# One request for both root norms, query and key parts read from the bank, and new orders of all engines in a two-layer kernel on eight cores

**Profiler page.** One profiled execution on the slowest core, in us unless ns is written; L12 is line 12 of the kernel. 1 busy time (PEld: TensorE's weight loads), 2 busy tenths in 40 slices (PEclk: granted clock), 3 DMA queues, 4 the chain that ended last, 5 costly groups with the idle time before them and its releaser, 6 DMA issues.

```text
span 259.1 us, 4966 instructions; the slowest of 8 cores (257.0 to 259.1 us)
## 1 busy us (share of the span) xinstructions
PE 224.6 (87%) x1760; PEld 157.5 (61%) x1760; DVE 166.5 (64%) x436; ACT 168.0 (65%) x299; POOL 54.9 (21%) x86
## 2 busy tenths in 40 slices
PE   0668887898599978989998999999989799989994
PEld 0346233343235635865565899899857588767983
DVE  4694778785979598747869884442764634674123
ACT  3346617366931824998877469581787897999730
...
DMA packets 8617, 14.95 MB, mean 58 GB/s; under 512 B 1010, under 2 KB 1914, under 8 KB 8594
## 3 DMA queue, kind: packets, MB, share of 16 engines
...
## 4 chain that ended last, share of the span: by engine, by line
PE 62%; DVE 14%; ACT 14%; issue 6%; POOL 2%; DMA 1%; DVEq 0%; ACTq 0%; POOLq 0%
PE ps L830 14%; PE ps L797 10%; PE ps L736 7%; PE ps L801 6%; PE ps L632 5%; DVE maxq L1275 4%; ACT ssm L963 4%; PE ps L635 3%; PE ps L714 2%; PE ps L674 2%; POOL probs_all L1128 2%; PE ps L702 2%; PE ps L563 2%; ACT L955 1%; PE ps L571 1%
## 5 line engine op out<-in xcount | busy, mean ns | idle before, releaser
L830 PE MATMUL ps<-w2s,mid 128*128 128x128 f32 x384 | 52.5, 282 | 0.1
L830 PEld LDWEIGHTS ps<-w2s,mid 128*128 128x128 f32 x384 | 47.7, 194 | 4.5 <-issue 2.1
L1011 ACT ACTIVATE mid<-ps,rest 128x256 f32<-128x256 f32 x64 | 27.8, 476 | 26.9 <-PE ps L797 24.6
L797 PE MATMUL ps<-h2T,w1s 128*128 128x256 f32 x128 | 35.2, 410 | 0.8 <-DVE maxq L1275 0.6
L1154 POOL TENSOR_TENSOR ssm<-ssm 128x512 f32<-128x512 f32 x16 | 20.3, 1268 | 58.7 <-DVE ssm L1383 58.7
L1275 DVE TENSOR_REDUCE maxq<-ps 128x2 f32<-128x256 f32 (+3 forms) x32 | 25.0, 819 | 9.4 <-PE ps L674 9.4
L797 PEld LDWEIGHTS ps<-h2T,w1s 128*128 128x128 f32 x128 | 23.8, 200 | 6.0 <-issue 2.1
L1440 DVE SCALAR_TENSOR_TENSOR acc<-ps,wts,acc 128x128 f32<-128x128 f32 x46 | 14.6, 347 | 16.8 <-PE ps L830 16.4
L1282 DVE CUSTOM_DVE_ANT_0 ssm<-ps,bias_kT 128x256 f32<-128x256 f32 (+1 forms) x32 | 16.2, 555 | 9.1 <-PE ps L681 9.0
L955 ACT ACTIVATE probs_all<-ps 128x768 f32<-128x768 f32 (+1 forms) x24 | 20.2, 883 | 2.8 <-PE ps L702 1.9
L736 PE MATMUL ps<-probs_all,v_mem 128*32 128x128 f32 (+1 forms) x384 | 21.6, 360 | 0.2
...
## 6 DMA issues: line engine op xcount, KB each, us to landing
...
```

The source lines that it names most:

```text
L797: ins = nc.tensor.matmul(ps[:, bank, 0:HW], w1s[:, e, tile(n % FT)], h2T[:, half(a)], start=True, stop=True)
L830: ins = nc.tensor.matmul(ps[:, out_bank(l, a, e), tile(i)], mid[:, m + P * i:m + P * (i + 1)], w2s[:, e, ft, :], start=(ft == 0 and i == 0 ...
L1011: nc.scalar.activation(mid[:, m:m + HW], ps[:, bank, 0:HW], ACT.Gelu, bias=b1c[:, n:n + 1], scale=1.0).then_inc(mid_ready[0], 1)
```

**Old kernel.**

| what | before |
|---|---|
| median of three runs | 260.52 us (260.46 to 260.97) |
| the profiled execution's own time | 261.01 us |
| its span on the slowest core | 259.1 us (257.0 to 259.1 on the eight) |
| TensorE busy | 224.6 us (87%) |
| DVE busy | 166.5 us (64%) |
| ScalarE busy | 168.0 us (65%) |
| GpSimd busy | 54.9 us (21%) |
| chain that ended last, by engine | PE 62%, DVE 14%, ACT 14%, issue 6% |

**Computes.**

```python
x = L0_attn_x                                   # (4, 512, 128)
xn = layernorm(x)
s = selective_scan(xn)                          # 16 states: delta, B, C from xn @ Wx.T, then @ Wout.T
#   block_fwd: h = ln(xn, g1, b1); causal attention of 16 heads of 8; a = o @ Wo + bo + xn;
#   h2 = ln(a, g2, b2); moe of 8 experts 128 -> 512 -> 128, weights of the top 2, gelu; moe + a
x = x + s * silu(block_fwd(xn))
xn = layernorm(x)
#   sparse_attn: keys at 68 offsets back, pos_bias by offset, softmax, out * sigmoid(gate) @ Wout
s = sparse_attn(xn)
x = x + s * silu(moe(xn))                       # 8 experts 128 -> 512 -> 128, top 2, gelu
```

**Patch.** The four engines' lists are new (SP's is kept). The reciprocal roots of layer 0's first two norms come from one GpSimd operation on eight columns. The first part of the queries and keys is written from PSUM straight into bfloat16, and the rest is formed against PSUM; DVE, not GpSimd, now takes the first part off the keys; the scale of the scores sits in the query weights and bias. `bc` is split into five steps, `bias:1` into four, and `delta` waits for the second of the five. Of the lists the diff shows ScalarE's whole and pieces of the others.

```diff
@@ orders: PE
-        turnx:0 bvec bc turnhh qk:0,0 projv:0,0 qk:0,1 delta stack:0,0,0 stack:0,0,1 stack:0,0,2 stack:0,0,3
-        stack:0,0,4 stack:0,0,5 stack:0,0,6 stack:0,0,7 max:0,0 max:0,1 max:0,2 max:0,3 max:0,4 max:0,5 max:0,6
...
-        mm2:0,1,22 mm1:0,1,30 mm2:0,1,23 mm2:0,1,24 mm2:0,1,25 mm2:0,1,26 mm2:0,1,27 mm2:0,1,28 mm2:0,1,29
-        mm2:0,1,30 mm1:0,1,31 qk:1,0 mm2:0,1,31 gate:0 mm1:1,0,0 mm1:1,0,1 mm1:1,0,2 stack:1,0,0 stack:1,0,1
...
-        mm2:1,0,26 mm2:1,0,27 mm2:1,0,28 mm2:1,0,29 mm2:1,0,30 mm2:1,0,31 pv:1,3 max:1,11 out:1,0,3 tp:8 mm2:1,1,0
-        mm2:1,1,1 mm2:1,1,2 mm2:1,1,3 mm2:1,1,4 max:1,12 mm2:1,1,5 mm2:1,1,6 tp:9 mm2:1,1,7 max:1,13 flatT:1,0 tp:10
-        max:1,14 attout:1,0 tp:11 max:1,15 projv:1,1 tp:12 tp:13 pv:1,4 out:1,1,0 pv:1,5 tp:14 out:1,1,1 pv:1,6
...
+        bvec turnhh turnx:0 qk:0,0 bc projv:0,0 qk:0,1 stack:0,0,0 delta stack:0,0,1 max:0,0 stack:0,0,2 stack:0,0,3
+        stB:0 max:0,1 max:0,2 stC:0 max:0,3 turn:0,0,0 stack:0,0,4 stack:0,0,5 unit:0,0 stack:0,0,6 stack:0,0,7
...
+        stack:1,0,1 mm2:0,1,24 mm2:0,1,25 max:1,0 mm2:0,1,26 max:1,1 mm2:0,1,27 mm2:0,1,28 mm2:0,1,29 mm2:0,1,30
+        mm2:0,1,31 tp:0 tp:1 projv:1,0 mm1:1,0,0 pv:1,0 mm1:1,0,1 mm1:1,0,2 mm1:1,0,3 mm1:1,0,4 mm1:1,0,5 turnx:1,1
...
+        mm2:1,1,22 mm2:1,1,23 tp:9 out:1,0,3 max:1,12 mm2:1,1,24 mm2:1,1,25 mm2:1,1,26 flatT:1,0 mm2:1,1,27
+        mm2:1,1,28 mm2:1,1,29 mm2:1,1,30 mm2:1,1,31 tp:10 attout:1,0 tp:11 pv:1,4 max:1,13 tp:12 out:1,1,0 pv:1,5
+        max:1,14 max:1,15 out:1,1,1 tp:13 tp:14 pv:1,6 tp:15 out:1,1,2 pv:1,7 out:1,1,3 flatT:1,1 attout:1,1
@@ orders: ACT, whole
-        pads rates turnx:0 turnhh qk:0,0 kmid:0,0 qk:0,1 stack:0,0,0 stack:0,0,1 stack:0,0,2 stack:0,0,3 stack:0,0,4
-        stack:0,0,5 stack:0,0,6 stack:0,0,7 kmid:0,1 delta stack:0,1,0 stack:0,1,1 stack:0,1,2 stack:0,1,3 unit:0,0
-        unit:0,1 unit:0,2 unit:0,3 osb:0,0,0 osb:0,0,1 bias:1 unit:0,4 unit:0,5 unit:0,6 stack:0,1,4 unit:0,7
-        stack:0,1,5 osb:0,0,2 dA:0 unit:0,8 osb:0,0,3 dA:1 dA:2 dA:3 stack:0,1,6 flatT:0,0 bias:3 unit:0,9 unit:0,10
-        unit:0,11 dA:4 dA:5 osb:0,1,0 dA:6 turnh:0 dA:7 rexp:0,0 stack:0,1,7 mm1:0,0,0 mm1:0,0,1 dA:8 mm1:0,0,2
-        mm1:0,0,3 mm1:0,0,4 mm1:0,0,5 mm1:0,0,6 wT:0 mm1:0,0,7 dA:9 mm1:0,0,8 mm1:0,0,9 mm1:0,0,10 mm1:0,0,11
-        mm1:0,0,12 mm1:0,0,13 mm1:0,0,14 mm1:0,0,15 mm1:0,0,16 mm1:0,0,17 unit:0,12 dA:10 unit:0,13 mm1:0,0,18
-        mm1:0,0,19 mm1:0,0,20 unit:0,14 unit:0,15 dA:11 unit:0,16 unit:0,17 unit:0,18 unit:0,19 osb:0,1,1 dA:12
-        unit:0,20 unit:0,21 unit:0,22 unit:0,23 dA:13 osb:0,1,2 dA:14 mm1:0,0,21 osb:0,1,3 mm1:0,0,22 mm1:0,0,23
-        dA:15 flatT:0,1 mm1:0,0,24 mm1:0,0,25 mm1:0,0,26 mm1:0,0,27 mm1:0,0,28 mm1:0,0,29 mm1:0,0,30 mm1:0,0,31
-        turnh:1 mm1:0,1,0 mm1:0,1,1 mm1:0,1,2 mm1:0,1,3 mm1:0,1,4 mm1:0,1,5 upd:0,0 sout mm1:0,1,6 mm1:0,1,7
-        mm1:0,1,8 mm1:0,1,9 mm1:0,1,10 mm1:0,1,11 mm1:0,1,12 mm1:0,1,13 mm1:0,1,14 mm1:0,1,15 rexp:0,1 turnx:1,0
-        mm1:0,1,16 mm1:0,1,17 mm1:0,1,18 mm1:0,1,19 wT:1 mm1:0,1,20 mm1:0,1,21 mm1:0,1,22 mm1:0,1,23 mm1:0,1,24
-        rexp:1,0 mm1:0,1,25 mm1:0,1,26 mm1:0,1,27 mm1:0,1,28 mm1:0,1,29 mm1:0,1,30 mm1:0,1,31 qk:1,0 gate:0 kmid:1,0
-        upd:0,1 mm1:1,0,0 mm1:1,0,1 stack:1,0,0 stack:1,0,1 stack:1,0,2 mm1:1,0,2 stack:1,0,3 stack:1,0,4 exp1:0
-        exp1:1 exp1:2 tp:0 exp1:3 tp:1 tp:2 osb:1,0,0 turnx:1,1 tp:3 stack:1,0,5 stack:1,0,6 osb:1,0,1 stack:1,0,7
-        gate:1 exp1:4 exp1:5 exp1:6 tp:4 exp1:7 tp:5 tp:6 tp:7 rexp:1,1 qk:1,1 mm1:1,0,3 osb:1,0,2 kmid:1,1
-        mm1:1,0,4 mm1:1,0,5 mm1:1,0,6 stack:1,1,0 stack:1,1,1 stack:1,1,2 stack:1,1,3 stack:1,1,4 stack:1,1,5
-        stack:1,1,6 stack:1,1,7 mm1:1,0,7 exp1:8 exp1:9 mm1:1,1,0 mm1:1,1,1 osb:1,0,3 exp1:10 tp:8 exp1:11 tp:9
-        exp1:12 tp:10 exp1:13 tp:11 exp1:14 exp1:15 upd:1,0 osb:1,1,0 tp:12 tp:13 osb:1,1,1 tp:14 osb:1,1,2 tp:15
-        mm1:1,1,2 mm1:1,1,3 mm1:1,1,4 mm1:1,1,5 mm1:1,1,6 mm1:1,1,7 osb:1,1,3 upd:1,1
+        pads rates turnhh turnx:0 qk:0,0 kmid:0,0 qk:0,1 stack:0,0,0 delta stack:0,0,1 kmid:0,1 stack:0,0,2
+        stack:0,0,3 dA:0 dA:1 dA:2 stack:0,0,4 stack:0,0,5 unit:0,0 stack:0,0,6 stack:0,0,7 dA:3 stack:0,1,0
+        stack:0,1,1 stack:0,1,2 stack:0,1,3 stack:0,1,4 stack:0,1,5 stack:0,1,6 stack:0,1,7 unit:0,1 unit:0,2
+        unit:0,3 osb:0,0,0 unit:0,4 unit:0,5 osb:0,0,1 unit:0,6 unit:0,7 osb:0,0,2 unit:0,8 unit:0,9 osb:0,0,3
+        unit:0,10 flatT:0,0 dA:4 dA:5 unit:0,11 unit:0,12 unit:0,13 osb:0,1,0 unit:0,14 unit:0,15 unit:0,16
+        unit:0,17 osb:0,1,1 unit:0,18 unit:0,19 turnh:0 dA:6 dA:7 dA:8 mm1:0,0,0 mm1:0,0,1 osb:0,1,2 mm1:0,0,2
+        mm1:0,0,3 mm1:0,0,4 rexp:0,0 dA:9 mm1:0,0,5 wT:0 mm1:0,0,6 mm1:0,0,7 mm1:0,0,8 mm1:0,0,9 mm1:0,0,10
+        mm1:0,0,11 mm1:0,0,12 mm1:0,0,13 mm1:0,0,14 mm1:0,0,15 unit:0,20 unit:0,21 unit:0,22 dA:10 dA:11 unit:0,23
+        dA:12 mm1:0,0,16 mm1:0,0,17 mm1:0,0,18 osb:0,1,3 dA:13 flatT:0,1 mm1:0,0,19 mm1:0,0,20 mm1:0,0,21 mm1:0,0,22
+        mm1:0,0,23 mm1:0,0,24 mm1:0,0,25 mm1:0,0,26 mm1:0,0,27 mm1:0,0,28 turnh:1 mm1:0,0,29 mm1:0,0,30 dA:14 bias:1
+        dA:15 mm1:0,0,31 mm1:0,1,0 mm1:0,1,1 mm1:0,1,2 bias:3 rexp:0,1 mm1:0,1,3 upd:0,0 mm1:0,1,4 mm1:0,1,5 wT:1
+        mm1:0,1,6 mm1:0,1,7 mm1:0,1,8 mm1:0,1,9 mm1:0,1,10 mm1:0,1,11 mm1:0,1,12 mm1:0,1,13 mm1:0,1,14 mm1:0,1,15
+        mm1:0,1,16 mm1:0,1,17 mm1:0,1,18 mm1:0,1,19 mm1:0,1,20 sout mm1:0,1,21 mm1:0,1,22 mm1:0,1,23 mm1:0,1,24
+        mm1:0,1,25 mm1:0,1,26 turnx:1,0 mm1:0,1,27 mm1:0,1,28 mm1:0,1,29 mm1:0,1,30 mm1:0,1,31 qk:1,0 gate:0
+        rexp:1,0 kmid:1,0 stack:1,0,0 stack:1,0,1 exp1:0 exp1:1 tp:0 tp:1 upd:0,1 mm1:1,0,0 mm1:1,0,1 osb:1,0,0
+        mm1:1,0,2 mm1:1,0,3 mm1:1,0,4 mm1:1,0,5 turnx:1,1 mm1:1,0,6 mm1:1,0,7 stack:1,0,2 stack:1,0,3 stack:1,0,4
+        stack:1,0,5 stack:1,0,6 stack:1,0,7 rexp:1,1 exp1:2 exp1:3 exp1:4 tp:2 tp:3 exp1:5 exp1:6 tp:4 qk:1,1 tp:5
+        kmid:1,1 osb:1,0,1 tp:6 osb:1,0,2 exp1:7 stack:1,1,0 stack:1,1,1 stack:1,1,2 stack:1,1,3 stack:1,1,4
+        stack:1,1,5 stack:1,1,6 stack:1,1,7 gate:1 mm1:1,1,0 mm1:1,1,1 mm1:1,1,2 mm1:1,1,3 mm1:1,1,4 mm1:1,1,5
+        mm1:1,1,6 mm1:1,1,7 upd:1,0 exp1:8 tp:7 tp:8 osb:1,0,3 exp1:9 exp1:10 tp:9 exp1:11 exp1:12 tp:10 upd:1,1
+        tp:11 osb:1,1,0 tp:12 exp1:13 osb:1,1,1 exp1:14 tp:13 exp1:15 tp:14 osb:1,1,2 tp:15 osb:1,1,3
@@ orders: DVE
-        zeros norm:0 norm:1 bvec rates bc qk:0,0 projv:0,0 qk:0,1 max:0,0 max:0,1 max:0,2 max:0,3 max:0,4 max:0,5
-        max:0,6 max:0,7 mparts:0,0,0 mparts:0,0,1 max:0,8 turn:0,0,0 max:0,9 turn:0,0,1 mparts:0,0,2 mparts:0,0,3
...
+        zeros norm:0 bvec norm:1 norm:2 rates qk:0,0 bc:0 bc:1 bc:2 projv:0,0 bc:3 bc:4 qk:0,1 dt max:0,0 stB:0
+        max:0,1 mparts:0,0,0 max:0,2 turn:0,0,0 max:0,3 scan:0 stC:0 mparts:0,0,1 max:0,4 turn:0,0,1 stB:1 max:0,5
+        mparts:0,0,2 scan:1 max:0,6 max:0,7 max:0,8 max:0,9 turn:0,0,2 mparts:0,0,3 max:0,10 turn:0,0,3 stC:1
...
@@ -608,9 +610,17 @@
                     pe.wait_ge(small_free, small("turnx", 1, a))
                     return xnT[1][:, half(1 - a)]
 
+
                 def queries_and_keys(l, a):
                     kT = keys_in(l, a)
-                    pe.wait_ge(pads_ready[l], 6 if l == 0 else 4)
+                    pe.wait_ge(pads_ready[l], 18 if l == 0 else 4)
                     ring_wait(pe, ("qk", l, a))
                     bank, nq = ring_bank(("qk", l, a)), P * ntiles(l)
                     nc.tensor.matmul(ps[:, bank, 0:HW], wkp[:], kT, start=True, stop=True)
@@ -620,10 +630,8 @@
                         .then_inc(qk_ps[l], 1)
 
                 def spread_pair(l, a, t):
-                    if (l, a, t) == (0, 0, 0):
-                        pe.wait_ge(pads_ready[0], 18)
                     pe.wait_ge(k_head[l], 2 * a + 2)
-                    pe.wait_ge(k_rest[l], 2 * a + 2)
+                    pe.wait_ge(k_rest[l], a + 1)
                     pe.wait_ge(q_parts[l], a + 1)
                     ring_wait(pe, ("stack", l, a, t))
                     bank, r, e = ring_bank(("stack", l, a, t)), slice(32 * (t % 4), 32 * (t % 4) + 32), t // 4
@@ -838,7 +846,7 @@
                     nc.tensor.matmul(ps[0:96, BC_BANK, :], wbc, xnT[0][:], start=True, stop=True).then_inc(bcd_ps, 1)
 
                 def delta():
-                    pe.wait_ge(bc_ready, 1)
+                    pe.wait_ge(bc_read, 1)
                     nc.tensor.matmul(ps[:, BC_BANK, :], wdelta, xnT[0][:], start=True, stop=True).then_inc(bcd_ps, 1)
 
                 def state_b(m):
@@ -902,10 +910,6 @@
                     act.wait_ge(pool_const, 2)
                     for e in range(2):
                         nc.scalar.copy(grouped(identp, e), by_group(ident[:], e)).then_inc(pads_ready[0], 1)
-                    act.wait_ge(front_loaded, 16)
-                    for o, w in ((wkp, wk0), (wqp, wq0)):
-                        for e in range(2):
```

(171 more changed lines are left out.)

74 lines of the change are left out of this document (28 added, 46 removed).

**Estimate beforehand.** The prediction took one dependent chain to bound the start, with TensorE and DVE mostly busy from 26 to 91 us. It summed 260.5 - 3 - 2.5 - 1.5 = 253.5 us, range 246.5 to 260 us.

**Effect.** The kernel now needs 5.1% less time.

| what | before | changed |
|---|---|---|
| median | 260.53 us (260.46 to 260.97) | 253.16 us (246.92 to 258.75) |
| ratio | | 0.9494 [0.9434, 0.9555] |
| measured again, in a later batch of runs | 261.18 us | 247.1 us (246.67 to 247.51), 0.9465 [0.9445, 0.9484] |
| profiled execution, own time | 261.01 us | 246.92 us |

Two of the first four executions of the changed kernel ran at a lower clock on some cores and took 257 to 259 us, hence the median of 253.16 us, which lies beside the forecast of 253.5 us by chance; the ratios compare undisturbed runs. The gain is 13 to 14 us, or 5.1 to 5.3%, where 7 us were forecast.

The account below looks back on a forecast made before the run.

Parts of the forecast that it names:

- The start, -3 us: Before the first stack matmul (20.30 us): query split first, one GpSimd request for both norms; 4 us earlier, 3 counted.
- The table loads, -2.5 us: ScalarE: the new order cuts table loads from 26 to 20, 7.7 us of ScalarE; 2.5 us counted.
- The middle, "I count nothing": 26 to 91 us: TensorE busy 86 to 90%, DVE 80 to 84%; nothing counted, earlier clock worth several us.
- The end, -1.5 us: Tail: 5.36 us of first products behind ScalarE's exponentials move ahead or between; output turns stay last; 1.5 us counted.
- The rival that would have given 263 us: Layer 1's first products: TensorE waits for weight transfers, clock low ten us longer; 263 us; slower at 0.16.

**Why: the sign was right, and about half of the gain came from where the prediction had no term.**

**Main cause.** The gain comes from the orders, and most of it from the order of layer 0. The changed code with the old orders of all engines took 0.9% longer than the kernel before; with the new orders for layer 0 only it took 3.7% less; with all of them 5.3% less (ratios 1.0091, 0.9631, 0.9465). So on a base of 261 us the code costs 2.4 us, layer 0's order gives 12.0 us, and layer 1's 4.3 us. Layer 0's part was cut once more: with its new order up to the last output turn of the attention and the old one behind it the ratio was 0.9972. So the first 113 us give 3.1 us, (1.0091 - 0.9972) x 261, and the work behind them 8.9 us, (0.9972 - 0.9631) x 261.

These shares are rough, for two reasons. The first two ratios are from a batch in which the kernel before took 264.82 us, and 261 us in the others; the excess lay on cores 0 to 3 (slowest span 263.0 us on average, 259.8 us on cores 4 to 7). By the slowest of cores 4 to 7 alone layer 0's order gives 11 us, 6.5 of them behind 113 us, and layer 1's 7 us. And the cut at 113 us has a join, with a wait of 2.7 us of its own, so part of what is put down to the work behind it is the price of the join. By either count at least 13 us, some of it the join's price, come from layer 0's order behind 113 us and layer 1's order together.

What the work behind 113 us does: before, the second half of layer 0's tokens handed its input to the experts at 148 us, because in the lists its attention product, turn and routing stood among and behind the scan's last states; in the new order they stand ahead of them, and the hand-over comes at 121 us. The experts of the second half then run beside the scan's tail: 17 of their 32 first products stand ahead of the last state's step in TensorE's new list, none in the old one. With the old order behind 113 us the hand-over came at 147 us and TensorE was busy for 18.54 of the 26 us from 117 on, at a clock of 0.74; in the changed kernel for 25.25 us at full clock, and in the kernel before, with the same late hand-over but other work left to do, for 24.41 us. That run moved other steps with the hand-over; the hand-over alone was not tried, so that it is the step that counts is argued from the traces and not shown.

**The start, -3 us: the mechanism held, the credit wasn't shown.** The first stack matmul came 3.3 us earlier (17.02 against 20.30 us). But the new order up to 46 us, or up to 93 us, with the old one behind it took 1.2 to 2.2% longer than the kernel before. Nothing gained at the start reached the end while the old order followed, though the places where the orders meet cost time of their own. One step was mis-sized in its cause as well: the single GpSimd request saves little, since eight columns take 1.66 us and four take 1.02, so 0.37 us of two requests' 2.03.

**The table loads, -2.5 us: the count was right, the price is open between nothing and 2.3 us.** 20 loads remain of 26. With six put back into the changed kernel, between the gelus of layer 0's second half, ScalarE was busy for 167.3 us in place of 159.8, and TensorE waited 2.9 us for these gelus, for which it never waits in the changed kernel. The ratio was 0.9419 [0.937, 0.9467] beside 0.9465 for the changed kernel; the times were 249.39 and 247.1 us, in different batches. So the 2.5 us are neither confirmed nor refuted, and they aren't the bulk of the gain. The Trainium skill, in "ScalarE activation tables: per-element evaluation and per-set limits", section "What a function is on this engine", puts functions of different sets one load of 1283 ns apart; the trace agrees on the size.

**The middle, "I count nothing", and no term behind it: the steps that failed.** The reading was that TensorE and DVE are both busy for most of 26 to 91 us, and that nothing is lost there. Two things were missed. The first is the clock, which the prediction named but gave no price: from 65 to 91 us it was 1.00 in place of 0.61. That alone isn't the gain: the run with the new order up to 113 us had 0.88 there (63 to 91 us) against 0.63 before, and gained 0.3%; extra matmuls that raised the clock of the old orders to 0.87 gained nothing, though they took TensorE's time as well. How much of the 14 us needs the higher clock stays open. The second is larger: the prediction had no term at all for 91 to 195 us, where a wide share of busy time (24.41 of 26 us from 117 on) hid that the second half's experts were waiting for a hand-over that stood late in the lists.

**The end, -1.5 us: not measured by itself.** The last block of first products that ran at 242.43 us before runs at 200.28 us now, as the prediction read from the lists. Layer 1's order as a whole gives 4 to 7 us. Without it TensorE is busy for 21.17 of the 26 us from 143 on, with it for 25.92, so part of this arises at the beginning of layer 1, ahead of the tail that the prediction looked at; no run separates the two.

**The rival that would have given 263 us, waits for layer 1's weights and a clock that stays low: the waits showed and were small.** The chain passes through a transfer of weights of 9.44 us at 167.28 us, but TensorE's whole wait for it from 169 to 195 us is one line. In a second profiled execution of the same kernel the slowest core waited longer, and behind the wait its clock was at 0.50 to 0.65 from 175 to 179 us. First the one, then the other:

```profile
PE ps L809 <- DMA w2s<-in_w: 0.3, 2, 0.2
```

```profile
PE ps L809 <- DMA w2s<-in_w: 2.7, 2, 2.3
```

So the wait costs TensorE 0 to 2.7 us by core and execution. The clock from 26 to 36 us was 0.50, as before, and full from 65 us on, where it was 0.61 up to 91 us before.

So the sum of 7 us was half of what came, and none of its three terms was shown at its size. The 247 us of the changed kernel lie at the low edge of the stated 246.5 to 260 us.
